# Normalising the rows of each norm on VectorE, in one operation per tile

### Which function is being tuned?

```python
def _layernorm(x, axis=-1, eps=1e-05):
    m = jnp.mean(x, axis=axis, keepdims=True)
    v = jnp.var(x, axis=axis, keepdims=True)
    return (x - m) / jnp.sqrt(v + eps)

x = x + 0.5 * _L0_ffn_ref(_layernorm(x), ...)   # 16 experts, top 2
x = x + _L0_attn_ref(_layernorm(x), ...)        # convolution and state-space mixer
x = x + 0.5 * _L0_ffn_ref(_layernorm(x), ...)
x = x + 0.5 * _L1_ffn_ref(_layernorm(x), ...)   # shared expert and 8 experts, top 2
x = x + _L1_attn_ref(_layernorm(x), ...)        # attention of 16 heads, causal
x = x + 0.5 * _L1_ffn_ref(_layernorm(x), ...)
```

### What does the change do?

The shift track on VectorE is replaced by one that computes (x - mean) * rstd for each tile, at the same places of VectorE's list. The copies leave ScalarE's list. The tile `shift` and its semaphore go; whoever waited for `r_xn_ready` now waits for VectorE.

```diff
-    "shift": [6.79, 13.18, 36.74, 63.27, 69.70, 89.75, 99.94, 115.33, 134.46, 162.09, 180.46, 209.26],
-    "xn": [7.16, 13.55, 37.61, 63.64, 70.07, 90.12, 100.31, 115.87, 135.19, 163.60, 180.83, 209.64],
+    "xn": [6.79, 13.18, 36.74, 63.27, 69.70, 89.75, 99.94, 115.33, 134.46, 162.09, 180.46, 209.26],
...
         @block.scalar
...
-            def rows_normalised():
-                for k, (kind, layer, q) in enumerate(BOUNDS):
-                    yield AT["xn"][k]
-                    act.wait_ge(S["r_shift_ready"], k + 1)
-                    for t in seq_tiles(q):
-                        ins = act.activation(xn[:, t, :], x[:, t, :], ACT.Identity, scale=rstd[:, t:t + 1], bias=shift[:, t:t + 1])
-                    ins.then_inc(S["r_xn_ready"], 1)
...
         @block.vector
...
-            def rows_shifted():
+            def rows_normalised():
                 for k, (kind, layer, q) in enumerate(BOUNDS):
-                    yield AT["shift"][k]
+                    yield AT["xn"][k]
                     dve.wait_ge(S["r_rstd_ready"], k + 1)
                     for t in seq_tiles(q):
-                        ins = dve.tensor_scalar(shift[:, t:t + 1], mv[:, t, 0:1], rstd[:, t:t + 1], -1.0, ALU.mult, ALU.mult)
+                        ins = dve.tensor_scalar(xn[:, t, :], x[:, t, :], mv[:, t, 0:1], rstd[:, t:t + 1], ALU.subtract, ALU.mult)
                         if t % ST:
-                            ins.then_inc(S["r_shift_ready"], 1)
+                            ins.then_inc(S["r_xn_ready"], 1)
                         else:
                             ch.add(ins)
```

More of the change, by code:

```diff
@@ L260, in build @@
                    "e_gatesT_ready", "x_summed0", "x_summed1")
-        ROWS = ("r_var_ready", "r_rstd_ready", "r_shift_ready", "r_xn_ready", "r_xnT_ready", "r_xhi_ready")
+        ROWS = ("r_var_ready", "r_rstd_ready", "r_xn_ready", "r_xnT_ready", "r_xhi_ready")
         ATTN = ("qk_ready", "roped", "qk_summed", "part_hi", "spread_ready", "v_ready", "v_copied", "s1_ready", "negmax",
@@ L309, in build @@
         stats, mv = sb("stats", [P, NT, 6]), sb("mv", [P, NT, 3])
-        vpe, rstd, shift = sb("vpe", [P, NT]), sb("rstd", [P, NT]), sb("shift", [P, NT])
+        vpe, rstd = sb("vpe", [P, NT]), sb("rstd", [P, NT])
         neghalf, euler, inverse_euler = sb("neghalf", [P, NT]), sb("euler", [P, ST, 2]), sb("inverse_euler", [P, ST, 2])
@@ L949, in _ @@
             both = range(NSEQ)
-            interleave(rows_normalised(), rows_high(), first_hi(), small_hi(), late_hi(), weights_high(), tap_hi(), gates_copied(), gates_act(),
+            interleave(rows_high(), first_hi(), small_hi(), late_hi(), weights_high(), tap_hi(), gates_copied(), gates_act(),
                        high_products(), *(softplus(q) for q in both), *(state_biased(q) for q in both), *(sums_exp(q) for q in both),
@@ L1376, in _ @@
             both = range(NSEQ)
-            interleave(rows(), rows_shifted(), rows_low(), first_low(), small_low(), weights_low(), tap_low(), routing(), swished(), products(), hidden(), last_low(),
+            interleave(rows(), rows_normalised(), rows_low(), first_low(), small_low(), weights_low(), tap_low(), routing(), swished(), products(), hidden(), last_low(),
                        summed(), gated_sums(),
```

### Where does the old version spend its time?

How to read it: one execution, slowest core, us unless ns; L and a number is a source line. 1 busy time by engine, 2 the same in 40 slices (tenths; PEclk the granted TensorE clock), 3 DMA queues, 4 the chain that set the end, 5 groups by cost and what they waited for, 6 DMA issues and landing times.

```text
span 236.5 us, 6401 instructions; the slowest of 8 cores (235.3 to 236.5 us)
## 1 busy us (share of the span) xinstructions
PE 224.6 (95%) x2483; PEld 174.3 (74%) x2483; DVE 180.2 (76%) x538; ACT 148.1 (63%) x256; POOL 135.0 (57%) x148
## 2 busy tenths in 40 slices
PE   6989999999999889999999999998899999999994
PEld 2357967878686668789998997664775677989993
DVE  1589876787688888787777887986639975877875
ACT  3367428999877766375655643669511699866561
POOL 2143551697679768488656642445601099965861
PEclk9999999999999999999999999999959999999999
DMA  5998788000000005000000000000000000000000
GB/s 134 290 349 240 173 285 315 9 4 0 3 1 0 3 6 174 0 4 1 3 0 3 0 4 3 0 3 0 3 3 0 3 0 6 3 3 0 25 0 25
DMA packets 7037, 12.28 MB, mean 52 GB/s; under 512 B 2272, under 2 KB 5088, under 8 KB 6496
## 3 DMA queue, kind: packets, MB, share of 16 engines
q1 hardware_dynamic: 6144, 10.48, 14.5%
q10 hardware_dynamic: 864, 1.40, 2.2%
HBM read 11.61 MB, written 0.26 MB: 50 GB/s over the span
## 4 chain that ended last, share of the span: by engine, by line
PE 81%; DVE 9%; ACT 4%; issue 3%; DMA 2%; POOL 0%; DVEq 0%; ACTq 0%; POOLq 0%
PE set L1469 29%; PE bO L1525 14%; PE set L1564 3%; PE set L1652 3%; PE set L1656 3%; PE set L1422 2%; PE bT L1761 2%; PE set L1677 2%; DVE work_mem L1144 2%; PE set L1389 2%; PE set L1504 2%; DMA x<-x_dram 2%; PE set L1397 2%; PE set L1623 2%; PE set L1612 1%
## 5 line engine op out<-in xcount | busy, mean ns | idle before, releaser
L707 POOL TENSOR_TENSOR work_mem<-work_mem 128x512 f16<-128x512 f32 (+1 forms) x59 | 66.8, 1141 | 43.9 <-ACT work_mem L866 43.8
L857 ACT ACTIVATE work_mem<-set 128x512 f32<-128x512 f32 (+1 forms) x60 | 34.6, 578 | 27.1 <-PE set L1469 25.0
L866 ACT ACTIVATE work_mem<-work_mem 128x512 f16<-128x512 f32 (+1 forms) x60 | 36.4, 614 | 14.1 <-DVE work_mem L1144 10.0
L1144 DVE TENSOR_TENSOR work_mem<-work_mem,set 128x512 f32<-128x512 f32 (+1 forms) x53 | 35.4, 669 | 10.5 <-PE set L1469 6.4
L772 POOL TENSOR_TENSOR seq_mem<-work_mem,seq_mem 128x1024 f16<-128x1024 f32 x9 | 19.1, 2132 | 13.2 <-ACT seq_mem L947 12.7
L1525 PE MATMUL bO<-w2F1hi,work_mem 128*128 128x128 f16 x248 | 24.0, 219 | 0.1
L675 POOL TENSOR_TENSOR rstd<-vpe,neghalf 128x2 f32<-128x2 f32 x12 | 8.5, 707 | 22.0 <-DVE vpe L1032 22.0
L1205 DVE SCALAR_TENSOR_TENSOR x<-bO,rgate,x 128x128 f32<-128x128 f32 x56 | 16.9, 345 | 2.8 <-PE bO L1525 2.6
L1163 DVE TENSOR_TENSOR work_mem<-work_mem,set 128x512 f32<-128x512 f32 (+1 forms) x24 | 15.4, 640 | 3.8 <-PE set L1504 3.2
L1525 PEld LDWEIGHTS bO<-w2F1hi,work_mem 128*128 128x128 f16 x248 | 17.1, 98 | 1.3 <-DVE x L1205 0.3
L834 ACT ACTIVATE xn<-x,shift,rstd 128x128 f32<-128x128 f32 x24 | 10.5, 485 | 10.1 <-DVE shift L1046 10.1
(11 more groups left out here) (276 smaller groups left out, 592.6 us busy)
## 6 DMA issues: line engine op xcount, KB each, us to landing
conv_mem<-convw_dram SPq DMA_DIRECT2D x1, 2304.0 KB, 15.2
stage_mem<-w1g_dram SPq DMA_DIRECT2D x1, 1152.0 KB, 10.0
stage_mem<-w1u_dram SPq DMA_DIRECT2D x1, 1152.0 KB, 12.1
stage_mem<-w_dram SPq DMA_DIRECT2D x1, 1152.0 KB, 14.6
conv_mem<-spreadm_dram SPq DMA_DIRECT2D x1, 512.0 KB, 4.3
stage_mem<-w1g_dram SPq DMA_DIRECT2D x1, 448.0 KB, 9.2
stage_mem<-w1u_dram SPq DMA_DIRECT2D x1, 448.0 KB, 12.8
stage_mem<-w_dram ACTq DMA_DIRECT2D x1, 448.0 KB, 13.0
```

What stands on the lines that cost most here:

```text
L707: pool.tensor_tensor(ehh[1][:, g % HHDEEP, 0:w], eh[:, g % HDEEP, 0:w], ehh[0][:, g % HHDEEP, 0:w], ALU.subtract)\
L857: act.activation(eact[:, g % 2, 0:st.width], gate_of(g)[:, 0:st.width], func, scale=scale).then_inc(S["e_act_ready"], 1)
L866: act.activation(ehh[0][:, g % HHDEEP, 0:w], eh[:, g % HDEEP, 0:w], ACT.Copy).then_inc(S["e_hhi_ready"], 1)
L1144: return dve.tensor_tensor(dst, act_of(g), up, ALU.mult)
```

### What were the times without the change?

| | |
|---|---|
| time, median of 3 executions | 240.22 us (238.07 to 266.89) |
| profiled execution, its own time | 238.34 us |
| its span, slowest core | 236.5 us (cores 235.3 to 236.5) |
| TensorE busy | 224.6 us (95%) |
| VectorE busy | 180.2 us (76%), 538 instructions |
| ScalarE busy | 148.1 us (63%), 256 instructions |
| GpSimd busy | 135.0 us (57%) |
| chain that ended last, by engine | PE 81%, DVE 9%, ACT 4%, issue 3%, DMA 2% |

### What did the forecast say?

The prediction took TensorE to bound the kernel (busy 95% of the span, 81% of the chain of waits). Its terms, -0.6 + 0.2 - 0.5 = -0.9 us on 238.34, gave 237.4 us, range 235.5 to 240.3.

### What happened to the run time?

Slower: a run takes 4.8% more time than it did.

| | before | changed |
|---|---|---|
| time, median | 239.44 us (4 runs) | 250.56 us (249.08 to 251.63, 4 runs) |
| ratio to the kernel before | | 1.048, 95% interval 1.0386 to 1.0574 |
| profiled execution: time, slowest span | 238.34, 236.5 us | 251.63, 249.8 us |
| spans of the cores | 235.3 to 236.5 | 243.7 to 249.8 |
| TensorE's granted clock, mean of the cores' means | 0.989 | 0.974 |

The change made the kernel slower by 11 to 12 us. First the page of the changed kernel: busy times, clock in 40 slices, the chain by engine, and the group of the new operation (count | busy us, mean ns).

What follows compares the result with a forecast made beforehand.

Steps and rivals of the forecast that it cites:

- 24 operations of 307 ns, VectorE gains 2.4 us: VectorE, all norms: each 208 ns shift becomes a 128-column operation estimated at 307 ns, 24 x 0.1 = 2.4 us more work.
- a row of four operations: VectorE's same form over 256 columns, 406 ns; halfway in width to it gave the estimate of 307 ns.
- A norm's rows are ready 0.6 us earlier.: At one norm: shifts 0.34, 0.02 and copies 0.88 us become about 0.61 us, so rows are ready some 0.6 us earlier.
- -0.6 us at the first norm: First norm, where the ScalarE copies stand on the chain of waits: 0.6 us won.
- +0.2 us at the second mixer norm: Second mixer norm, on the chain by its shifts in a run of VectorE work: 0.2 us lost.
- -0.5 us from ScalarE's freed slots: ScalarE, rid of 24 copies: tanh, Silu or exp can start earlier, allowed another 0.5 us.
- The way to the other side: VectorE on the chain at every norm, 0.4 us per operation: 4.8 us more, 243.1 us; slower by over 2%, chance 0.04.
- a lone shift pair on the chain: VectorE's only shift pair found on the chain of waits, taken as speaking against the 243.1 us case.

### Why was the prediction wrong?

Predicted were 237.4 us (235.5 to 240.3) and no change beyond 2%; the kernel went from 239.4 us (238.5 when measured again with more runs) to 250.6. The main cause: GpSimd begins its next long operation just behind the power -1/2, at about the moment when VectorE begins to normalise (at seven of the twelve norms), and VectorE's new operation is held until GpSimd's has ended. With GpSimd told to wait for the rows at these seven norms, and nothing else altered, the kernel took 240.39 us in place of 250.56. That is shown, and shown from the other side as well: with only the five norms moved at which GpSimd is idle it took 238.51 us, against 238.48 for the kernel before; with only the other seven it took 249.57. What is held is one form of operation: with GpSimd free and VectorE's operation written in the form that also sums its output (and without the mean), no operation took over 348 ns and the kernel took 240.47 us. So about 10 of the 12 us by which the change exceeds the 238.49 of the kernel before go with the hold-up, and 2 us stay when these operations are not held.

Point by point:

- **The step that failed: 24 operations of 307 ns, VectorE gains 2.4 us.** Unhindered the operation takes 343 ns, so the size of a free one was nearly right. The mean was 672 ns, and VectorE was 10 us more busy. The group took 15.1 us, and 7.2 where GpSimd waited for it, so VectorE stood held for 7.9 us. The prediction gave the duration no term for GpSimd at all. What longer work of VectorE costs without a hold-up is at most the 2 us that remained; the prediction had booked 0.2 for it. The duration was taken from a row of four operations that ran with hardly any GpSimd work beside them, and was used for places where GpSimd starts work by design.
- **"A norm's rows are ready 0.6 us earlier."** True at five norms (1.24 us or more of shifts and copies against 0.60), and worth nothing: those five alone gave a ratio of 1.0006 (0.9996 to 1.0015). At the other seven a pair took 1.10 to 2.40 us, where shifts and copies had taken 1.25 to 2.39; at one of them the rows came 1.0 us later than before (2.28 against 1.25), at the others within 0.7.
- **"-0.6 us at the first norm, +0.2 us at the second mixer norm, -0.5 us from ScalarE's freed slots."** The first and the last came to nothing that can be measured. At the first norm the rows were mostly not what TensorE waited for: in the kernel before, on six of the eight cores, it transposed them only 0.5 to 1.4 us after they were written, when the constant tile `ident`, which the transposition needs, had arrived from memory. And the prediction took the shifts on the chain at 69 us for the second mixer norm's, while they are those of the fifth norm, the first of the third layer; there the pair took 1.10 us in place of 0.33, so VectorE lost 0.8 us and not 0.2. ScalarE was 9 us less busy, but nothing came sooner for it in time: with five norms moved to VectorE, the first among them, GpSimd's power for the seventh norm began at 98.25 us, in the kernel before at 98.09 (medians of the cores).
- **The way to the other side** had the right engine and the wrong mechanism: 0.4 us for each operation, at each norm, 243.1 us. It was set aside because of a lone shift pair on the chain. In fact the chain of the kernel before has three, at 7.04, 69.44 and 98.90 us, though that is still far from twelve. And an operation need not be on the chain to push what is behind it. The same operations added to the kernel before, for a tile that nobody reads, cost as much as the change (251.67 us, of which 1.7 were a wait at the start that the addition brought along). What came late was VectorE's other work, products of the experts and the remainder of the attention's values (`va`): TensorE's three main waits for it grew from 1.9 to 7.7 us.
- **What the sum had no term for: TensorE's clock.** The mean granted clock of the cores fell from 0.989 to 0.974. Over mean spans of 235.9 and 246.4 us that is 2.6 and 6.5 us of full-speed time, so at most 3.9 of the 10.5 us between the spans; with GpSimd waiting it was 0.989 again. So the fall follows from the hold-up and is part of what it cost. The traces show it behind holes that held-up VectorE work tears into TensorE's: no work from 170 to 172 us, then 1.2 GHz until 178 us. But not every such hole brings it. On two cores of the one profiled execution TensorE waited for the same 1.9 us behind the sixth norm; core 7 then had a granted clock of 0.60 for 4 us and core 4 kept 1.00. Their spans were 249.8 and 243.7 us. Of these 6.1 us 3.0 were there before that hole (the sixth norm's pair began at 93.25 us on core 7 and at 90.20 on core 4; core 7 had also had a clock of 0.72 from 75 to 81 us), and 1.4 came between it and the seventh norm. What decides whether the clock falls is open.

Two rows of the kernel before, for the points above: the third pair of shifts on the chain, and TensorE's first transposition on core 0, where the copies had ended at 7.38 us (start us, us, what; idle before, and what ended it):

```profile
98.90 0.28 DVE shift L1046 x2
```

```profile
8.62 0.44 PE L1432 MATMUL bT<-ident,xn 128*128 128x128 f32 x2 [1.39 <-DMA ident<-ident_dram]
```

Core 7, and then core 4, of the changed kernel at and behind the hole at the sixth norm (columns as above: length, busy us and count of PE, PEld, DVE, ACT, POOL, granted clock, DMA share, GB/s):

```profile
94.00:96.00 2.00, 0.29 (x3) 0.01 (x1) 2.00 (x3) 0.00 (x0) 1.44 (x2) 1.00 0.92 358
96.00:100.00 4.00, 3.82 (x31) 3.08 (x32) 2.94 (x11) 1.92 (x4) 1.17 (x2) 0.60 0.02 5
```

```profile
90.00:94.00 4.00, 2.10 (x19) 1.37 (x17) 3.71 (x5) 1.20 (x3) 2.40 (x3) 1.00 0.71 231
94.00:100.00 6.00, 5.97 (x93) 5.62 (x91) 5.08 (x25) 2.22 (x5) 4.49 (x8) 1.00 0.01 3
```

Could it have been read beforehand? The trace before held three signs. Two of them are in its VectorE groups by shape (count | busy us, mean ns | idle before):

```profile
L1363 DVE TENSOR_TENSOR seq_mem<-work_mem,seq_mem 128x1024 f16<-128x1024 f32 x3 | 4.2, 1387 | 1.8 <-ACT seq_mem L947 1.8
...
L1249 DVE TENSOR_SCALAR seq_mem<-set,slope 128x512 f32<-128x512 f32 x2 | 1.5, 746 | 0.0
...
L1286 DVE TENSOR_SCALAR seq_mem<-seq_mem,hmv,hrstd 128x256 f32<-128x256 f32 x4 | 1.5, 406 | 0.0
...
L1232 DVE TENSOR_SCALAR conv_mem<-set,slope 128x256 f32<-128x256 f32 x2 | 1.0, 482 | 0.2 <-ACT set L878 0.2
```

The first: from `set`, in PSUM, a TENSOR_SCALAR takes (746 - 482) / 256 = 1.03 ns a column and 482 ns for 256 columns; from SBUF to SBUF it takes 406 ns for the same width. So far the trace before. With the 343 ns that the new operation takes unhindered, known only afterwards, it is (406 - 343) / 128 = 0.49 ns a column, about half. The form that the change brings in so runs at double rate, as far as two widths can tell. By the Trainium skill, "VectorE: DVE Perf Modes", section "Mode 2×_2P — use both read ports for one tensor", a float32 operation with one tensor source, from SBUF to SBUF, uses both of VectorE's read ports for it. And by the Trainium skill, "SBUF — State Buffer", section "SBUF: two separate sides", the second pair of ports is shared with GpSimd, and held by one engine for a whole instruction while "the other fully blocks". The trace agrees: three pairs ended 0.34, 0.08 and 0.09 us behind the GpSimd operation beside them. The Trainium skill, "SBUF — State Buffer", section "Who interferes with whom", excepts the form that also writes out its accumulator; the run with that form agrees, with 348 ns at most.

The second sign is L1363, which reads two tensors from SBUF: one of three took 1717 ns, the others 1218 and 1226. The timeline of the kernel before has it beginning under a GpSimd operation that ends at 162.95:

```profile
160.82 2.13 POOL L772 TENSOR_TENSOR seq_mem<-work_mem,seq_mem 128x1024 f16<-128x1024 f32 x1 [0.42 <-DVE seq_mem L1353]
...
162.32 1.72 DVE L1363 TENSOR_TENSOR seq_mem<-work_mem,seq_mem 128x1024 f16<-128x1024 f32 x1 [0.94 <-ACT seq_mem L947]
```

The third was in the order itself: GpSimd makes `rstd`, so it may well be at its next operation when VectorE, released by `rstd`, starts on the rows. It was busy for 57% of the span, and was met at seven of twelve norms.

### What carries over to other kernels?

Before an operation moves to VectorE, ask what GpSimd does at that moment, most of all where GpSimd's own result releases it: a mean duration from quiet places says nothing of a busy one (343 ns and 917 ns here), and min/median/max of a line shows the hold-up at once. Operations with an input from PSUM, the moments of the same rows, and the form that sums its output were not held here: the form decides, and at 128 columns the double-rate one gained nothing for the risk (343 ns against 344, though the sum then costs 84 ns to read). And an engine that is far from full and rarely on the chain still has a list in order: a hold of 2 us in it is paid by everything behind it, at times with a slower TensorE clock on top where it tears a hole.

### What was not expected of the hardware?

- One VectorE operation, 128 x 128 float32 from SBUF to SBUF, took between 335 and 2148 ns by what GpSimd did. Its neighbours did not vary so: `work_mem` products with one source in PSUM took at most 689 ns in 53 operations, and the moments of the rows 275 to 295 ns in 24, among them two from 139.79 to 140.28 us, beside a GpSimd operation from 139.98 to 141.14.

```profile
L1135 DVE TENSOR_TENSOR work_mem<-work_mem,set x53: 410/686/689, 16.9 to 244.3; 128x512 f32<-128x512 f32 x50, 128x256 f32<-128x256 f32 x3
```

```profile
L1014 DVE BATCH_NORM_STATS2 stats<-x x24: 275/281/295, 4.6 to 221.4; 128x6 f32<-128x128 f32 x24
```

- At 128 columns the double-rate form took 343 ns and the summing form 344 ns (with 84 ns more to read the sum), though from 128 to 256 columns a double-rate operation grew by only 0.49 ns a column.
- With GpSimd made to wait, its long operation at 163.35 us moved under the two-source L1356 at 164.34, which then took 2215 ns in place of the 1218 and 1225 of the other two: a hold-up taken away in one place came back, smaller, in another.
- Relieving ScalarE of 10 of its copies, in a kernel where TensorE is 95% busy, changed the time by 0.0 us; the interval was 0.2% wide.
